# Gated cross-attention with a feed-forward layer on eight cores: first keys and values in one pass, loads packed, mask in slots of its own

### What does this kernel compute?

```python
x = x + jnp.tanh(g_xattn[0]) * xattn(_layernorm(x), ctx_1024, mask)
x = x + jnp.tanh(g_ffn[0]) * ffn(_layernorm(x))

def xattn(q, k, mask):                       # k is the context, and v too
    qp = relu(einsum('bsd,de->bse', q, Wq) + bias_q)
    kp = relu(einsum('bsd,de->bse', k, Wk) + bias_k)
    vp = relu(einsum('bsd,de->bse', k, Wv) + bias_v)
    scores = relu(einsum('bqe,bke->bqk', qp, kp))
    return relu(einsum('bqk,bke->bqe', scores / sqrt(dk) + mask, vp))

def ffn(x):                                  # weights are int32 / 127
    h = silu(einsum('bsd,hd->bsh', x, wg)) * einsum('bsd,hd->bsh', x, wu)
    return einsum('bsh,dh->bsd', h, wd)
```

### What was edited?

- Keys and values of tiles 0 to 3 are built together, chunk by chunk, the keys in the four banks and the values in the four accumulators. The first meeting therefore waits until VectorE has staged the fourth value, and meetings run one tile further behind the keys and values.
- The key weights and the first half of the context come in one load a chunk (512 KB), and so do the query weights and the second half; the two biases are one load, and identity, query bias and gates another.
- The second-half context is split ahead of all staging. The mask gets three slots that lie where `ffn_down` is later; its first three loads wait for no check, and `x` is loaded before the fourth.
- Norm statistics, normalisation, square roots and the checks of mask and down weights take other places in VectorE's and ScalarE's order. The weight flag is turned ahead of the second attention in place of within it.
- There are 12 products of zeros at the start in place of 7.

```diff
-    WARM_UP = 7
+    MASK_SLOTS = 3
+    WARM_UP = 12
...
-    ring += [("z", 1, j) for j in range(TILES)] + [("q", 1, e) for e in range(DC)]
-    ring += [("z", 2, j) for j in range(TILES)] + [("weight flag",)]
+    ring += [("z", 1, j) for j in range(TILES)] + [("q", 1, e) for e in range(DC)] + [("weight flag",)]
+    ring += [("z", 2, j) for j in range(TILES)]
...
+        with nc.sbuf_tensor("mask_rows", [P, MASK_SLOTS * MASK_T * S], f32) as mask_rows:
+            mask_slots = [mask_rows[:, n * MASK_T * S:(n + 1) * MASK_T * S].rearrange("p (t n) -> p t n", t=MASK_T)
+                          for n in range(MASK_SLOTS)]
...
+            kind, t = name
+            return acc[t] if kind == "v" and t < TILES else bank[place[name] % BANKS]
+
         hi_order = [name for name in ring if name[0] in "kvzq"]
...

...
+            def pair(c):
+                return rows[:, 2 * c:2 * c + 2, :].rearrange("p a n -> p (a n)")
...
             for c in range(DC):
                 cols = slice(c * P, (c + 1) * P)
...
+                sp.dma_start(pair(c), first_in[cols, :]).then_inc(wk_ctx_loaded[c], 16)
+                sp.dma_start(raw[:, c, :], w_v[cols, :]).then_inc(wv_loaded[c], 16)
             for c in range(DC):
-                sp.dma_start(rows[:, DC + c, :], w_v[c * P:(c + 1) * P, :]).then_inc(w_loaded[DC + c], 16)
...
-            for c in range(DC):
...
-            for t in range(TILES, KT):
+                sp.wait_ge(first_split, 3 * c + 2)
+                sp.dma_start(pair(c), second_in[c * P:(c + 1) * P, :]).then_inc(wq_ctx_loaded[c], 16)
+
+            def load_mask(m):
+                sp.dma_start(mask_slots[m % MASK_SLOTS],
+                             mask_t[m * MASK_T * P:(m + 1) * MASK_T * P, :].rearrange("(t p) n -> p t n", p=P)) \
+                    .then_inc(mask_loaded[m], 16)
+
+            for m in range(MASK_SLOTS):
+                load_mask(m)
+            for t in range(KT):
+                sp.wait_ge(ctx1_split, t // 2 + 1)
+                sp.wait_ge(wq_split, t // 2 + 1)
                 sp.dma_start(rows[:, t, :], x[t * P:(t + 1) * P, :]).then_inc(x_loaded[t], 16)
+            for m in range(MASK_SLOTS, MASK_LOADS):
+                sp.wait_ge(mask_checked, m - MASK_SLOTS + 1)
+                load_mask(m)
...
             pool.wait_ge(first_split, 2)
...
+            pool.dma_start(bias_kv[:, :], b_kv.to_broadcast([P, 2 * D])).then_inc(biases_loaded, 16)
+            pool.dma_start(consts[:, :], constants).then_inc(consts_loaded, 16)
             for c in range(DC):
                 pool.wait_ge(wq_hi_done, c + 1)
...
-            for n in range(DOWN_LOADS):
-                pool.wait_ge(mask_loaded, 16 * (n + 2))
+            for n in DOWN_ORDER:
+                pool.wait_ge(mask_checked, MASK_LOADS if n + MASK_SLOTS < MASK_LOADS else n + 1)
...
             for c in range(DC):
...
+                act.wait_ge(wk_ctx_loaded[c], 16)
+                nc.scalar.activation(wk_hi[:, c, :], rows[:, 2 * c, :], copy).then_inc(first_hi, 1)
+                nc.scalar.activation(ctx_hi[0][:, c, :], rows[:, 2 * c + 1, :], copy).then_inc(first_hi, 1)
+                act.wait_ge(wv_loaded[c], 16)
+                nc.scalar.activation(wv_hi[:, c, :], raw[:, c, :], copy).then_inc(first_hi, 1)
...
+            for c in range(DC):
+                act.wait_ge(wq_ctx_loaded[c], 16)
+                nc.scalar.activation(ctx_hi[1][:, c, :], rows[:, 2 * c + 1, :], copy).then_inc(ctx1_hi_done, 1)
+                nc.scalar.activation(wq_hi[:, c, :], rows[:, 2 * c, :], copy).then_inc(wq_hi_done, 1)
+            act.wait_ge(consts_loaded, 16)
+            nc.scalar.activation(bqk, bqk, copy, scale=SCORE_SCALE).then_inc(consts_ready, 1)
+            nc.scalar.activation(tg[:, :], gates, ACT.Tanh).then_inc(consts_ready, 1)
+            act.wait_ge(eps_set, 1)
             for i in range(len(kv_pairs)):
                 keys_values(i)
...
                 if i == 4:
                     square_root(0)
+                if i == 6:
+                    square_root(1)
             for j in range(TILES):
                 z_part(0, j)
-            square_root(1)
...
             def attention(masked):
                 for j in range(TILES):
                     z_part(1, j)
-                check_weights(2)
-                check_weights(3)
+                for i in range(2, 6):
...
                 for e in range(1, DC):
                     query(1, e)
-                check_weights(4)
-                check_weights(5)
-                z_part(2, 0)
-                z_part(2, 1)
-                check_weights(6)
-                z_part(2, 2)
-                z_part(2, 3)
-                check_weights(7)
+                    if e < 3:
+                        check_weights(5 + e)
+                for j in range(TILES):
+                    z_part(2, j)
...
+                first(3 * c, rows[:, 2 * c, :], wk_hi[:, c, :], wk_lo[:, c, :])
+                first(3 * c + 1, rows[:, 2 * c + 1, :], ctx_hi[0][:, c, :], ctx_lo[0][:, c, :])
+                first(3 * c + 2, raw[:, c, :], wv_hi[:, c, :], wv_lo[:, c, :])
             for c in range(DC):
-                first(2 * DC + c, rows[:, DC + c, :], wv_hi[:, c, :], wv_lo[:, c, :])
-            dve.wait_ge(biases_loaded, 16 * 3)
-            FIRST_CHECK = 2
+                dve.wait_ge(ctx1_hi_done, c + 1)
+                nc.vector.tensor_tensor(ctx_lo[1][:, c, :], rows[:, 2 * c + 1, :], ctx_hi[1][:, c, :].bitcast(f32), ALU.subtract) \
+                    .then_inc(ctx1_split, 1)
+            dve.wait_ge(biases_loaded, 16)
...
             for i in range(len(kv_pairs)):
                 keys_values(i)
-                if i == 1:
-                    for c in range(DC):
-                        dve.wait_ge(ctx1_hi_done, c + 1)
-                        nc.vector.tensor_tensor(ctx_lo[1][:, c, :], raw[:, c, :], ctx_hi[1][:, c, :].bitcast(f32), ALU.subtract) \
-                            .then_inc(ctx1_split, 1)
-                if FIRST_CHECK <= i < FIRST_CHECK + MASK_LOADS:
-                    check_mask(i - FIRST_CHECK)
+                if i == 3:
+                    check_mask(0)
+                    norm_scale(0)
                 if i == 4:
-                    norm_scale(0)
-                if i == FIRST_CHECK + MASK_LOADS - 1:
+                    check_mask(1)
+                    for j in range(TILES):
+                        normalise(0, j)
+                if i == 5:
+                    check_mask(2)
+                    norm_scale(1)
+                if i == 6:
+                    check_mask(3)
                     dve.wait_ge(mask_checked, MASK_LOADS)
                     dve.wait_ge(flags_cleared, 1)
                     largest(0, mask_max)
-                    for j in range(TILES):
-                        normalise(0, j)
-                if i == 6:
-                    norm_scale(1)
-                    check_down(0)
-                    dve.wait_ge(consts_ready, 2)
-                    nc.vector.tensor_scalar(tg_ffn[:, :], tg[:, 1:2], DEQUANT, DEQUANT, ALU.mult, ALU.mult).then_inc(tg_ready, 1)
+                    check_down(1)
+            check_down(2)
+            dve.wait_ge(consts_ready, 2)
+            nc.vector.tensor_scalar(tg_ffn[:, :], tg[:, 1:2], DEQUANT, DEQUANT, ALU.mult, ALU.mult).then_inc(tg_ready, 1)
             set_flag(0, ("mask flag",), 0.0)
             for j in range(TILES):
                 z_part(0, j)
...
-            check_down(1)
-            check_down(2)
+            check_down(0)
...
                 query(1, 2)
-                query(1, 3)
-                for j in range(TILES):
-                    z_part(2, j)
                 dve.wait_ge(down_squared, 1)
                 dve.wait_ge(weight_checked, 2 * DC)
                 largest(1, weight_max)
+                query(1, 3)
                 set_flag(1, ("weight flag",), EXACT * EXACT)
+                for j in range(TILES):
+                    z_part(2, j)
                 if masked:
...
             def free_bank(name):
                 n = place[name]
                 if n >= BANKS:
-                    old = ring[n - BANKS]
+                    old = ring[n - (BANKS if n >= 3 * BANKS else 2 * BANKS)]
                     if old[0] in ("k", "v"):
                         pe.wait_ge(staged_kv, staged_count(old))
...
             def meet(t):

                 pe.wait_ge(split_done, ready_count(("v", t)))
+                if t == 0:
+                    pe.wait_ge(staged_kv, staged_count(("v", TILES - 1)))
...
                         turn(u + 1, 2 * e + 1)
-                    if (u, e) == (1, DC - 2):
-                        turn_flags(1, ("weight flag",))
...
-            for c in range(DC):
-                tiles = [(bank[n], slice(n * P, (n + 1) * P)) for n in range(TILES)]
-                pe.wait_ge(first_hi, 2 * c + 2)
+            def first_tiles(c, n, dsts, hi, lo):
+                tiles = [(dst, slice(t * P, (t + 1) * P)) for t, dst in enumerate(dsts)]
```

(116 more changed lines are left out.)

5 lines of the change are left out of this document (removed).

### What did one profiled run look like?

The page is one execution under the profiler, slowest core; times in us unless marked ns, Lnnn a source line. Parts: engine busy times, 40 slices in busy tenths (PEclk is TensorE's granted clock), DMA queues, the critical chain, the costliest instruction groups (busy, mean ns, idle before and its releaser), DMA issues.

```text
span 277.3 us, 2903 instructions; the slowest of 8 cores (269.8 to 277.3 us)
## 1 busy us (share of the span) xinstructions
PE 259.6 (94%) x1129; PEld 212.7 (77%) x1129; DVE 131.6 (47%) x211; ACT 95.6 (34%) x155; POOL 16.3 (6%) x25
## 2 busy tenths in 40 slices
PE   4995999999939999999889999999999999999995
PEld 3774888888728878888668888888888888888883
DVE  2638976194895548762515543321224322122234
ACT  3524712120134655649724423222212121212220
POOL 0400621011060000000000000000000000000000
PEclk9996899999968999999979999999999999999999
DMA  6969129863959920000000000000000300000004
GB/s 111 323 156 332 73 88 267 251 172 133 301 175 295 377 74 1 0 2 0 2 5 2 0 1 1 2 0 0 0 2 28 123 0 2 0 0 0 2 0 151
DMA packets 9462, 23.95 MB, mean 86 GB/s; under 512 B 976, under 2 KB 1232, under 8 KB 9440
## 3 DMA queue, kind: packets, MB, share of 16 engines
q1 hardware_dynamic: 6416, 13.63, 15.0%
q0 software_dynamic: 3024, 10.03, 12.8%
HBM read 21.56 MB, written 2.10 MB: 85 GB/s over the span
## 4 chain that ended last, share of the span: by engine, by line
PE 72%; DMA 16%; DVE 7%; SPq 2%; issue 2%; ACT 0%; DVEq 0%
PE bank L858 32%; DMA rows<-mask_t_dram 9%; PE acc L872 8%; PE acc L871 8%; DMA rows<-w_v_dram 5%; PE bank L710 4%; PE acc L710 4%; PE bank L712 4%; PE bank L711 4%; PE acc L711 4%; PE acc L712 3%; DVE small L504 3%; PE bank L756 3%; DMA rows<-x_dram 2%; DVE bn L530 1%
## 5 line engine op out<-in xcount | busy, mean ns | idle before, releaser
L858 PE MATMUL bank<-turned,gate_up 128*128 128x512 f32 x192 | 47.1, 400 | 1.9 <-issue 1.9
L676 DVE TENSOR_TENSOR staged<-bank,staged 128x512 f32<-128x512 f32 x24 | 16.6, 691 | 67.2 <-PE bank L858 64.9
L858 PE MATMUL bank<-shared,gate_up 128*128 128x512 f32 x192 | 45.1, 389 | 0.0
L858 PEld LDWEIGHTS bank<-turned,gate_up 128*128 128x128 f32 x192 | 37.1, 194 | 10.2 <-issue 2.3
L858 PEld LDWEIGHTS bank<-shared,gate_up 128*128 128x128 f32 x192 | 36.0, 188 | 7.5
L871 PE MATMUL acc<-ffn_down,value_hidden 128*128 128x512 f32 x96 | 37.7, 393 | 0.0
L872 PE MATMUL acc<-ffn_down,value_hidden 128*128 128x512 f32 x96 | 37.4, 389 | 0.0
L466 ACT ACTIVATE value_hidden<-staged 128x512 fp32r<-128x512 f32 x24 | 15.2, 632 | 46.9 <-DVE staged L676 46.9
L461 ACT ACTIVATE staged<-bank 128x512 f32<-128x512 f32 x24 | 14.4, 598 | 44.9 <-PE bank L858 44.9
L678 DVE TENSOR_TENSOR value_hidden<-staged,value_hidden 128x512 fp32r<-128x512 f32 x24 | 16.6, 693 | 19.5 <-ACT value_hidden L466 19.5
L872 PEld LDWEIGHTS acc<-ffn_down,value_hidden 128*128 128x128 f32 x96 | 18.0, 188 | 3.6
(11 more groups left out here) (93 smaller groups left out, 389.8 us busy)
## 6 DMA issues: line engine op xcount, KB each, us to landing
rows<-mask_t_dram SPq DMA_DIRECT2D x4, 1024.0 KB, 8.1
ffn_down<-wd_t_dram POOLq DMA_DIRECT2D x3, 1024.0 KB, 7.6
gate_up<-wu_t_dram POOLq DMA_DIRECT2D x4, 768.0 KB, 12.6
gate_up<-wg_t_dram POOLq DMA_DIRECT2D x4, 768.0 KB, 13.5
raw<-ctx_t_dram SPq DMA_DIRECT2D x8, 256.0 KB, 10.7
rows<-x_dram SPq DMA_DIRECT2D x8, 256.0 KB, 6.6
out_dram<-rows SPq DMA_DIRECT2D x7, 256.0 KB, 2.1
rows<-w_k_dram SPq DMA_DIRECT2D x4, 256.0 KB, 7.0
```

What stands on the lines that cost most here:

```text
L676: nc.vector.tensor_tensor(s, bank[place["u", b, c] % BANKS][:, :], s, ALU.mult).then_inc(hid_full, 1)
L858: last = mm(dst[:, :], left, right, start=(i == 0 and not large), stop=(i == len(terms) - 1))
```

### How long did it take before?

| | before |
|---|---|
| timed runs | 279.68 us median of 3 (277.13 to 279.82) |
| profiled execution, slowest core (core 5) | span 277.3 us; the times above are those of the timed runs |
| spans of the eight cores | 269.8 to 277.3 us |
| PE / DVE / ACT / POOL busy | 94% / 47% / 34% / 6% |
| HBM read, written | 21.56 MB, 2.10 MB: 85 GB/s over the span |
| granted TensorE clock | mean 0.966 on core 5, 0.990 on core 0 |

### What happened to the run time?

Run time went up by 1.2%.

| | before | after |
|---|---|---|
| timed runs, one chip | 279.81 us median of 5 (277.13 to 287.68) | 282.66 us median of 5 (281.91 to 298.67) |
| ratio to before | | 1.0123, 95% interval 1.0063 to 1.0183 |
| spans of the eight cores | 269.8 to 277.3 us | 278.9 to 280.9 us |
| PE busy, slowest core | 94% | 98% |
| mean granted clock of the cores | 0.966 to 0.990 | 0.889 to 0.892 |

The profiled run of after took 282.66 us, with a span of 280.9 us. In two of the five runs one die was slower still (286.40 and 298.67 us); the ratio leaves them out.

The account below looks back on a forecast made before the run. It took TensorE, busy 94% of the span, to bound the kernel: 17.3 us won less 5.5 us given back leaves 12, so 279.7 - 12 = 267.7, put at 267.0 us, range 261.5 to 274.0 us.

Parts of the forecast that it names:

- the five more products of zeros: At the start: five more warm-up products should keep the clock up into the first chunk, about 1 us won.
- the slow products between 21 and 37 us of the kernel before: Behind the 3.4 us wait: 49 products at 0.272 us each, granted clock 0.80, about 2.3 us lost, to be won back.
- the 3.4 us wait: Between the first keys and first values: goes, as all 96 first-half products enter eight banks as chunks land; 3.4 us won.
- the 5.2 us after the mask loads: VectorE late to the last key and value: the mask's own slots remove most of it; 5.2 us booked as won.
- the 1.9 us before the FFN: The weight flag's wait: goes, as the flag is turned one attention stage earlier; 1.9 us won.
- the half clock behind them: Slow clock after the three waits: 2.3 us, some 2 us and perhaps 1.5 us won back.
- the 12 forecast: Whole kernel: net gain in us, 17.3 us won less 5.5 us given back.
- The fourth wait: One of four waits counted on TensorE's path; the prediction's sum gave it no term of its own.
- the turn of the weight flag: At the flag's new place, one attention stage earlier: up to 1 us more waiting, given back.
- the first meeting of keys and values: New wait until VectorE stages the last value: 2 to 3 us of waiting and 2 us of clock given back.

### Why was the prediction wrong?

The prediction was 267 us, in a range of 261.5 to 274, with 0.93 on faster; where the change was first measured it made the kernel 1.2% slower, 282.66 against 279.81 us.

**What decided it: the five more products of zeros.** The prediction booked them as 1 us won, by keeping the clock up into the first chunk. They did bring all eight cores to full speed in the first chunk, by some 8 us. But in four of five runs on that chip all eight cores then fell to a granted clock of 0.81 by 14 us and stayed there for some 160 us; in the fifth one die was held and the other not at all (263.7 to 267.3 us a core). A product took 0.2625 us in place of 0.227, which is 22 us over the stretch. That the five products call this hold up was shown on another chip, where nothing but their number was changed; a run is called limited here when a core of it has a mean clock under 0.95. There the changed kernel took 282.19 us with 12 such products (limited in 8 of 8 runs) and 272.89 us with 7 (2 of 6); the kernel before took 289.51 us with 12 (8 of 8) and 278.73 us with 7 (1 of 11). So the products alone cost 9 to 11 us there, in either kernel, and turn a gain of 2.2% (0.9776 of before, 0.9727 to 0.9825) into a loss of 1.2% (282.19 against 278.73 us), the same as where the change was first measured. The failed step is the term "about 1 us" for the warm-up, and the assumption under the whole sum that a product costs 0.225 us once TensorE no longer waits.

The Trainium skill, in "TensorE: Matmul & The Clock Gate" (section "Seeing it yourself"), describes a peak-current limiter that takes a die to 13/16 of the clock, within 5 to 20 us of a third core's dense products starting, and holds it while the load lasts. The level agrees (13/16 = 0.8125, here 0.81), and so does the time of the fall: the real products started at 6.2 to 7.3 us, and the clock fell at 11 to 14 us. The rest does not, and the measurement decides: cores 4 and 5 were held at 0.81 while cores 6 and 7 of the same die showed 1.00, and the clock came back after some 160 us with TensorE busy for all of the 30 us from 190 to 220 us at 1.00. By the page's rule the kernel before would have been at 13/16 for nearly all of its span; its cores showed a mean of 0.966 to 0.990.

**The hold was in the trace before.** The prediction took the slow products between 21 and 37 us of the kernel before (0.272 us each, clock 0.80) for the price of the 3.4 us wait ahead of them. The windows of the same core show two things in one:

```profile
17.00:18.00 1.00, 1.00 (x5) 0.83 (x4) 0.00 (x0) 0.00 (x0) 0.00 (x0) 0.87 0.24 68
18.00:19.00 1.00, 1.00 (x5) 0.82 (x5) 0.00 (x0) 0.00 (x0) 0.00 (x0) 0.81 0.09 27
25.00:26.00 1.00, 1.00 (x4) 0.80 (x3) 1.00 (x2) 0.00 (x0) 0.00 (x0) 0.50 0.95 242
30.00:31.00 1.00, 1.00 (x5) 0.82 (x5) 1.00 (x2) 1.00 (x3) 0.93 (x1) 0.81 0.02 8
33.00:34.00 1.00, 1.00 (x6) 0.82 (x5) 1.00 (x2) 0.00 (x0) 1.00 (x1) 1.00 0.00 0
```

The clock fell to 0.81 at 17 to 18 us, with TensorE busy and the wait still 2 us away, and was there again from 28 to 32 us. Only the 0.50 in between followed the wait. A level that no idle stretch explains was the sign that the products had a second price.

**The old waits.** The prediction took away the 3.4 us before the first values, the 5.2 us after the mask loads and the 1.9 us before the FFN, with the half clock behind them. All three are gone from the trace after. In a limited run that is worth little to see, since a slower TensorE also waits less; but on the six unlimited cores of a later run at most 0.3 us was left of any of them, and where the limit stayed away, the changed kernel took 271.90 to 274.60 us, 0.9727 of before (0.9641 to 0.9813). On 279.81 us that is 272.2 us, 7.6 us won of the 12 forecast, and inside the range that was given. The fourth wait that the prediction named, 2.3 us between the zeros and the first products, it put at nothing, and rightly: the five more zeros fill it, and the first products still start at 6.2 to 7.3 us, against 7.2 us before on the slowest core.

**The new waits: one was seen, two were not.** They show on core 2 of the changed kernel in a run where that core was not limited (L706 is a product of a meeting or of attention, L760 the turn of the weight flag):

```profile
PE acc L706 <- DVE key_query L477: 3.0, 1, 3.0
PE bank L760 <- DVE flags L510: 3.0, 1, 3.0
PE acc L706 <- DVE staged L489: 2.7, 1, 2.7
```

The last is the first meeting of keys and values, waiting for VectorE to stage the fourth value: forecast 2 to 3 us, measured 2.7 us here, and from none to 2.7 us on the other five unlimited cores. The second is the turn of the weight flag, forecast at up to 1 us, measured 3.0 us on all six: it was moved ahead of the second attention, where ScalarE still had checks of weights to do between the queries. The timelines of ScalarE and VectorE (start, duration, instruction, idle before) show it:

```profile
118.36 1.47 ACT L397 ACTIVATE bias_kv<-gate_up 128x1536 bf16<-128x1536 f32 x1
119.73 0.19 ACT L397 ACTIVATION_READ_ACCUMULATOR bias_kv<-gate_up 128x1 f32 x1
```

```profile
120.02 0.17 DVE L510 TENSOR_REDUCE flags<-small 128x1 f32<-128x11 f32 x1 [0.85 <-ACT bias_kv L397]
```

The eighth check ends at 119.9 us, VectorE then takes the maximum, and TensorE goes on at 120.3 us. The 1.9 us wait did not go; it moved and grew to 3.0 us. The first of the three had no place in the prediction at all: 3.0 us at the branch on the mask flag, before the first attention. The row names VectorE, but VectorE's split of the first query had ended at 81.6 us and TensorE stood still from 87.6 to 90.65 us. The FFN weights were still loading until then (371 GB/s from 84 to 88 us, 33 GB/s behind):

```profile
84.00:88.00 4.00, 3.62 (x16) 2.65 (x15) 1.02 (x2) 2.62 (x5) 0.00 (x0) 1.00 1.02 371
88.00:92.00 4.00, 1.35 (x3) 1.16 (x4) 2.93 (x3) 0.97 (x2) 0.00 (x0) 0.74 0.11 33
92.00:96.00 4.00, 4.00 (x11) 2.95 (x10) 0.12 (x1) 0.00 (x0) 0.00 (x0) 0.50 0.01 2
```

In the kernel before, the slowest core passed this branch without a wait at some 101 us, with its loads over. The kept traces of all kernels, with eight cores each, bear the link out. On the 28 cores that loaded at 290 GB/s or more in the 2 us before this branch, TensorE stood still for 2.3 to 3.8 us; on the 38 that loaded at 18 GB/s or less, for 0.9 us at most. And with a pause of 3.6 us put in ahead of it, near 87 us, all eight cores found the loads over (8 GB/s at most) and waited 0.3 us at most. It is not the later arrival that counts: with the pause near 19 us the cores came to the branch as late, at up to 96.6 us, but with loads still under way, and waited 2.3 to 3.7 us. So the loads hold the branch up; what it needs from their queues is not shown. The clock then goes to 0.50, and the 12 products from 90.65 to 95.91 us take 5.26 us that cost 12 x 0.227 = 2.72 us at full speed: 2.5 us more.

The two unforeseen terms, 3.0 us at the branch and 2.0 us more than forecast at the flag, are the size of the 5 us between 267 and 272 us. With the half clock behind them they are more than that, so another term must have been larger or smaller than forecast; the sum is not closed.

**Why a limited run is not 22 us slower.** In the run with one pair of cores limited, the pair took 280.4 and 280.2 us and the six others 263.1 to 270.9 us. The three waits of core 2 (8.7 us) were 0.4 us in all on limited core 5, and no half clock follows a wait that is not there. Core 6, whose clock never fell in that run, gives the sum: it took 263.1 us with 3.0 us of waiting at the flag and 1.7 us at the branch, and 263.1 + 22 - (4.7 - 0.4) = 280.8 us, against 280.4 and 280.2 us measured on the limited pair.

**What did not decide it.** That an idle stretch would end the limit fell: in a limited run of the kernel before with 12 products, TensorE idled from 19 to 22 us, its clock went to 0.50 and came back to 0.81 until some 175 us. And the changed kernel with a pause of 4 us put in near 19 us was still limited in 1 of 9 runs, with a pair of cores at a mean clock of 0.891, which is that of the full 160 us.

**What stays open.** Why 12 products call the limit up and 7 rarely do. In the traces from the chip of the comparison all eight cores with 12 ran at full speed by 6 to 8.4 us. With 7, four cores did too, and the other four, which stood still ahead of the first chunk or ran it at half clock, only by 10 to 13 us. So in that run the early full speed of four cores did not bring the limit. Whether it is that all eight reach it together, or the longer run of work, no experiment here tells apart. Nor is it known why chips differ. Over all kernels, 12 products against 7 were limited in 16 of 16 against 3 of 17 runs on the chip of the comparison, in 4 of 11 against none of 7 on a second, and in 2 of 18 against 1 of 17 on a third, where the number made no difference; on the chip of the first measurement the changed kernel was run with 12 alone. Last, the kernel before had falls of only some 3 to 15 us there, on cores 0 to 5, and why they were short is open. What the five products win where the limit stays away was not measured on one chip: with 12 the changed kernel took 0.9727 of before on one, with 7 it took 0.9775 (0.9730 to 0.9820) on another.

### What carries over to other kernels?

A warm-up is not free: products put in to raise the clock can bring a limit on it that lasts far longer than they do, so measure their number by itself, on more than one chip and with all cores, and read the granted clock of each core before any wait. When the busy share of TensorE rises and the time does not fall, price one product in a stretch before and after. A flag that is moved ahead in one engine's order must be priced in the order of the engine that feeds it, here ScalarE's eight checks. And where a kernel gets faster ahead of a branch, look at what still loads when it gets there.

### What did the runs show of the hardware?

- The granted clock has a third level beside 0.50 and 1.00: 0.81, with a product of 512 columns at 0.2625 us against 0.227 us at 1.00. It falls on pairs of cores (0 and 1, 2 and 3, 4 and 5, 6 and 7), and where it came at 10 to 14 us it lasted some 160 us in the kept traces: 14 to 173 us on core 0 of the changed kernel. Falls of 3 to 15 us near 17 to 32 us occur too. A few runs had a whole die (298.67 and 306.33 us) or a pair (297.55 and 300.57 us) at a mean of 0.81 to 0.83.
- An idle stretch put 0.50 on top of it and did not clear it (19 to 22 us on core 5 of the limited kernel before).
- At 0.81 a product is only 16% longer, not the 23% of the clock (1 / 0.81). At 0.81 of 2.4 GHz, 512 columns take 0.263 us, which is what was measured; at 2.4 GHz they would take 0.213 us, and 0.227 us was measured.
- The column of the granted clock shows 1.00 in the first microseconds, where the products of zeros start 0.44 us apart (12 from 1.6 to 6.9 us on core 4 of the changed kernel). There the time of a product tells the clock, not the column.
- A branch of TensorE took 2.3 to 3.8 us while 290 GB/s or more were loading, and at most 0.9 us at 18 GB/s or less.
